# Attention from transposed scores, with the maximum's subtraction and the low parts on GpSimd

## What was changed

The keys and no longer the queries are projected, in the second block, and kept; the queries (the transposed tokens with a constant added) are split there, stored to DRAM and loaded back in the third block. Scores are made with the keys on the partitions, so that the probabilities come out as the weights of the last product and are not transposed. The maximum of each query is kept as a running maximum over the chunks, folded, and brought to a row by TensorE transposes once per group of 256 queries (8 chunks, each of 256 queries and 512 keys in four tiles of 128). GpSimd subtracts that row from each chunk ahead of Exp, and takes the low part of the probabilities; ScalarE does Exp twice, once into the high part. A column of ones in the values gives the sum of the probabilities. The loops are written out, with no hardware loop.

```diff
-CPT = S // CH
-CPB = 2 * CPT
-NB = NT // 2
-HPC = CH // BANK
-EXP_LAG = 5
-T_LAG = 6
+KPC = CH // GW
+CPU = NT // KPC
+NCH = NG * CPU
+RING = 10
+SHIFT_LAG = 8
+EXP_LAG = 9
+PV_LAG = 10
+VO = D + 2
+VW = VO + D
+SIDE = 0.0625
...
+        def key_half(pe, f, par, half):
+            if half == 0:
+                pe.wait_ge(xt_lo, f + 1)
+                pe.wait_ge(q_read, f + 1)
             i = 0
             for k in range(KD):
                 hi, lo = (a[:, k, half * P:(half + 1) * P] for a in (a_hi, a_lo))
+                for left, right in passes(hi, lo, st_hi[:, par, k, :], st_lo[:, par, k, :]):
+                    mm = nc.tensor.matmul(ps_x[:, half, :], left, right, start=i == 0, stop=i == 3 * KD - 1)
                     i += 1
+            mm.then_inc(k_ready, 1)
+        def key_high(act, f, half):
+            act.wait_ge(k_ready, f * KD + KD)
+            nc.scalar.activation(key_hi[:, half, bass.ds(f * GW, GW)], ps_x[:, half, :], ACT.Identity,
+                                 bias=k_bias[:, half:half + 1]).then_inc(k_high, 1)
+        def key_low(dve, f, half):
+            dve.wait_ge(k_high, f * KD + KD)
+            toks = bass.ds(f * GW, GW)
+            nc.vector.scalar_tensor_tensor(key_lo[:, half, toks], ps_x[:, half, :], k_bias[:, half:half + 1],
+                                           key_hi[:, half, toks].bitcast(F32), ALU.add, ALU.subtract).then_inc(k_low, 1)
+        def query_copies(act, f):
+            act.wait_ge(xt_ready, f + 1)
+            after(act, q_split, f)
+            after(act, q_stored, 32 * f)
+            nc.scalar.activation(qs_hi[:], ps_x[:], ACT.Identity, bias=side[:])
+            nc.scalar.activation(qx[:], ps_x[:], ACT.Identity, bias=side[:]).then_inc(q_read, 1)
+        def query_low(pool, f):
+            pool.wait_ge(q_read, f + 1)
+            after(pool, q_stored, 32 * f)
+            nc.gpsimd.tensor_tensor(qs_lo[:], qx[:], qs_hi[:].bitcast(F32), ALU.subtract).then_inc(q_split, 1)
 
         def xn_transposes(pe, f):
             pe.wait_ge(xn_ready, f + 1)
+            after(pe, k_low, f * KD)
...
         def xn_low(dve, f, par):
-            dve.wait_ge(xt_hi, f + 1)
+            dve.wait_ge(q_read, f + 1)
...
+                    def store_queries(f):
+                        sp.wait_ge(q_split, f + 1)
+                        for part, tile in enumerate((qs_hi, qs_lo)):
+                            sp.dma_start(q_dram[bass.ds(f, 1), part].rearrange("o p k w -> p (o k) w"), tile[:].bitcast(F32)).then_inc(q_stored, 16)
...
-                    def keep(f, par):
-                        after_both(pool, xt_lo, f + 1, pool_const, 4)
-                        nc.gpsimd.tensor_copy(xn_hi[:, :, bass.ds(f * GW, GW)], st_hi[:, par].bitcast(F32))
-                        nc.gpsimd.tensor_copy(xn_lo[:, :, bass.ds(f * GW, GW)], st_lo[:, par].bitcast(F32)
-                                              ).then_inc(kept, 1)
                     def body(j):
                         for p in range(2):
                             if there(2 * j + p + 1, NG):
-                                keep(2 * j + p + 1, 1 - p)
+                                query_low(pool, 2 * j + p + 1)
...
                             if more:
                                 values_gates(f, 1 - p)
-                            else:
-                                pe.wait_ge(kept, 1)
                                 for half in range(KD):
-                                    query_half(0, half, ps_x[:, half, :])
+                                    key_half(pe, f, 1 - p, half)
...
                                 xn_high(act, f, 1 - p)
+                                query_copies(act, f)
...
+                                13: lambda: more and key_low(dve, f, 0),
+                                14: lambda: more and key_low(dve, f, 1),
...
+                    def load_queries(u):
+                        after(sp, scores, CPU * (u - 1))
+                        sp.wait_ge(q_stored, 32 * (u + 1))
+                        for part, tile in enumerate((q_hi, q_lo)):
+                            sp.dma_start(tile[:, u % 2].bitcast(F32), q_dram[u, part]).then_inc(q_loaded[u % 2], 16)
...
+                    sp.wait_ge(y_done, NG)
+                    sp.wait_ge(ex_ready, NG * GT * NE)
+                    load_queries(0)
+                    load_queries(1)
...
+                    def score(s, bank):
+                        u, c = divmod(s, CPU)
+                        for b in range(BANK // GW):
+                            tile = c * KPC + bank * (BANK // GW) + b
+                            keys = slice(tile * P, (tile + 1) * P)
+                            i = 0
+                            for k in range(KD):
+                                for left, right in passes(key_hi[:, k, keys], key_lo[:, k, keys], q_hi[:, u % 2, k, :], q_lo[:, u % 2, k, :]):
+                                    mm = nc.tensor.matmul(ps_s[:, s % 2, bank * BANK + b * GW:bank * BANK + (b + 1) * GW], left, right,
+                                                          start=i == 0, stop=i == 3 * KD - 1)
+                                    i += 1
                         return mm
 
+                    def weigh(v, half):
+                        u, c = divmod(v, CPU)
+                        pe.wait_ge(plo_done, 2 * v + half + 1)
+                        for b in range(BANK // GW):
+                            tile = c * KPC + half * (BANK // GW) + b
+                            for t in range(GT):
+                                cols = slice((half * (BANK // GW) + b) * GW + t * P, (half * (BANK // GW) + b) * GW + (t + 1) * P)
+                                hi, lo = p_hi[:, v % 2, cols], p_lo[:, v % 2, cols]
+                                nc.tensor.matmul(ps_w[:, t, 0:VO], hi, vals[:, tile, 0:VO], start=tile == 0, stop=False)
+                                nc.tensor.matmul(ps_w[:, t, 0:D], hi, vals[:, tile, VO:VW], start=False, stop=False)
+                                mm = nc.tensor.matmul(ps_w[:, t, 0:VO], lo, vals[:, tile, 0:VO], start=False, stop=tile == NT - 1)
                         mm.then_inc(pv_done, 1)
 
+                    def turn_maxima(u):
+                        pe.wait_ge(folded, u + 1)
+                        after(pe, row_ready, u)
+                        for t in range(GT):
+                            tr = nc.tensor.transpose(ps_m[:, 1, t * P:(t + 1) * P], high[:, t * P:(t + 1) * P], ident[:])
+                        tr.then_inc(turned, 1)
+                    def spread_maxima(u):
+                        pe.wait_ge(wide_ready, u + 1)
+                        for t in range(GT):
+                            tr = nc.tensor.transpose(ps_m[:, 0, t * P:(t + 1) * P], high_wide[:, t, :], ident[:])
+                        tr.then_inc(shift_there, 1)
...
+                    for s in range(NCH + PV_LAG):
+                        v = s - PV_LAG
+                        if s < NCH:
+                            if s % CPU == 0:
+                                pe.wait_ge(q_loaded[s // CPU % 2], 32 * (s // CPU // 2 + 1))
+                            after(pe, a_done, s - 1)
+                            score(s, 0)
+                        if s % CPU == 1 and CPU < s <= NCH + 1:
+                            spread_maxima(s // CPU - 1)
+                        if s < NCH:
+                            score(s, 1).then_inc(scores, 1)
+                        if v >= 0:
+                            if v % CPU == 0:
+                                after(pe, o_read, v // CPU)
+                            weigh(v, 0)
+                            weigh(v, 1)
+                        if s % CPU == 0 and 0 < s <= NCH:
+                            turn_maxima(s // CPU - 1)
...
+                    for s in range(NCH + PV_LAG + 1):
+                        e = s - EXP_LAG
+                        if 0 <= e < NCH:
+                            act.wait_ge(shifted, e + 1)
+                            after(act, pv_done, 2 * (e - 1))
+                            nc.scalar.activation(p_hi[:, e % 2], ring[:, e % RING], ACT.Exp, scale=0.1)
+                            nc.scalar.activation(ring[:, e % RING], ring[:, e % RING], ACT.Exp, scale=0.1).then_inc(exp_done, 1)
+                        if s < NCH:
+                            act.wait_ge(scores, s + 1)
+                            after(act, plo_done, 2 * (s - RING + 1))
+                            after(act, b_done, s - 1)
+                            nc.scalar.activation(ring[:, s % RING], ps_s[:, s % 2], ACT.Tanh)
+                            nc.scalar.activation(th[:, s % 2], ps_s[:, s % 2], ACT.Tanh, scale=0.5).then_inc(tanh_done, 1)
+                        u, c = divmod(s - PV_LAG, CPU)
+                        if c == CPU - 1 and 0 <= u < NG:
+                            act.wait_ge(rinv_ready, u + 1)
+                            after(act, y_ready, GT * u)
+                            for t in range(GT):
```

(115 more changed lines are left out.)

407 lines of the change are left out of this document (113 added, 294 removed).

## What the kernel has to compute

```python
x = L0_attn_x                                    # [1, 4096, 256], float32
xn = _layernorm(x, axis=-1)
# attention
q = xn @ Wq.T + bq;  k = xn @ Wk.T + bk;  v = xn @ Wv.T + bv
qk = q @ k.T                                     # [4096, 4096]
theta = 0.5 + 0.2 * sigmoid(qk) + 0.15 * tanh(qk) + 0.1 * relu(qk)
s = (softmax(theta, axis=-1) @ v) @ Wo.T + bo
# gated part: top 2 of 8 experts, each a 256x256 linear layer
gates = softmax(xn @ gate_w.T + gate_b);  top_gates, top_idx = top_k(gates, 2)
g = silu(sum over the two experts of top_gates * (expert_w[e] @ xn + expert_b[e]))
out = x + s * g
```

## The kernel as it stood

| what | before |
|---|---|
| time, median of 3 runs | 1112.38 us |
| the profiled execution's span | 1110.2 us |
| PE (TensorE) busy | 1081.8 us (97%), 5932 matmuls |
| DVE (VectorE) busy | 876.8 us (79%) |
| ACT (ScalarE) busy | 644.6 us (58%) |
| POOL (GpSimd) busy | 104.0 us (9%), 161 instructions |
| attention, first to last score matmul | 249.0 to 1075.0 us |
| granted TensorE clock | 1.00 from 50 to 1000 us |

### Its profile

The page is one execution under the profiler, slowest core; times in us unless marked ns, Lnnn a source line. Parts: engine busy times, 40 slices in busy tenths (PEclk is TensorE's granted clock), DMA queues, the critical chain, the costliest instruction groups (busy, mean ns, idle before and its releaser), DMA issues.

```text
span 1110.2 us, 18144 instructions
## 1 busy us (share of the span) xinstructions
PE 1081.8 (97%) x5932; PEld 921.6 (83%) x5932; DVE 876.8 (79%) x1641; ACT 644.6 (58%) x951; POOL 104.0 (9%) x161
## 2 busy tenths in 40 slices
PE   5999999998999999999999999999999999999997
PEld 4778888886888888888888888888888888888886
DVE  6878888879887877778777878778887777877883
ACT  3122222216666676766676666676667666676663
POOL 3120000000010000000000000000001010000001
PEclk9999999999999999999999999999999999999999
DMA  8011111000000000000000000000000000000000
GB/s 285 19 39 38 38 38 38 29 20 29 1 15 15 29 14 14 14 15 14 14 14 14 14 14 14 14 14 14 14 14 14 14 17 16 23 14 14 15 15 10
DMA packets 28139, 28.13 MB, mean 25 GB/s; under 512 B 2747, under 2 KB 27860, under 8 KB 27860
## 3 DMA queue, kind: packets, MB, share of 16 engines
q1 hardware_dynamic: 26752, 26.75, 7.6%
q10 hardware_dynamic: 1364, 1.08, 0.3%
HBM read 19.44 MB, written 8.39 MB: 25 GB/s over the span
## 4 chain that ended last, share of the span: by engine, by line
issue 76%; PE 17%; POOL 4%; DVE 2%; DMA 1%; POOLq 0%; ACT 0%; SPq 0%; DVEq 0%; ACTq 0%
PE ps_e L523 13%; PE ps_v L497 2%; POOL att L1061 1%; POOL att L1058 1%; POOL g_sb L1064 1%; PE ps_x L185 1%; DMA wk_sb<-in_wk 1%; DVE stats L267 0%; PE ps_a L323 0%; DVE acc L693 0%; PE ps_y L512 0%; PE ps_v L505 0%; PE ps_b L323 0%; DVE eb_rows L403 0%; DVE st_lo L197 0%
## 5 line engine op out<-in xcount | busy, mean ns | idle before, releaser
L897 PE MATMUL ps_o<-vals,p_hi 128*128 128x512 f32 x1024 | 379.7, 405 | 3.2 <-DVE p_lo L989 3.1
L899 PE MATMUL ps_o<-vals,p_lo 128*128 128x256 f32 x1024 | 286.0, 279 | 0.0
L1005 DVE SCALAR_TENSOR_TENSOR th<-ps_s,r_cur,th 128x1024 f32<-128x1024 f32 x128 | 164.3, 1284 | 100.6 <-ACT tz L980 100.6
L940 ACT CAST p_hi<-ps_t 128x512 fp32r<-128x512 f32 x256 | 148.5, 588 | 138.2 <-PE ps_o L899 131.6
L897 PEld LDWEIGHTS ps_o<-vals,p_hi 128*128 128x128 f32 x1024 | 192.4, 188 | 42.8 <-DVE p_lo L989 4.6
L989 DVE TENSOR_TENSOR p_lo<-ps_t,p_hi 128x512 fp32r<-128x512 f32 x256 | 176.9, 691 | 63.6 <-ACT p_hi L940 62.7
L870 PE MATMUL ps_s<-xn_hi,q_hi 128*128 128x512 f32 x512 | 201.3, 393 | 4.1 <-DVE th L1005 4.1
L870 PE MATMUL ps_s<-xn_hi,q_lo 128*128 128x512 f32 x512 | 201.9, 394 | 0.0
L870 PE MATMUL ps_s<-xn_lo,q_hi 128*128 128x512 f32 x512 | 201.2, 393 | 0.0
L978 ACT ACTIVATE th<-ps_s,r_cur 128x1024 f32<-128x1024 f32 x128 | 142.8, 1116 | 96.7 <-PE ps_s L870 96.7
L899 PEld LDWEIGHTS ps_o<-vals,p_lo 128*128 128x128 f32 x1024 | 193.4, 189 | 4.8
(11 more groups left out here) (148 smaller groups left out, 1010.3 us busy)
## 6 DMA issues: line engine op xcount, KB each, us to landing
silu_gate_scratch<-g_sb SPq DMA_DIRECT2D x16, 256.0 KB, 2.2
x_in<-in_x SPq DMA_DIRECT2D x32, 128.0 KB, 2.1
g_in<-silu_gate_scratch SPq DMA_DIRECT2D x32, 128.0 KB, 2.1
out_y<-g_sb SPq DMA_DIRECT2D x32, 128.0 KB, 1.7
x_in<-in_x SPq DMA_DIRECT2D x14, 256.0 KB, 2.8
x_all<-in_x SPq DMA_DIRECT2D x3, 1024.0 KB, 14.5
ew<-in_expert_t SPq DMA_DIRECT2D x2, 1024.0 KB, 9.4
x_all<-in_x ACTq DMA_DIRECT2D x1, 1024.0 KB, 6.5
```

The costliest lines, as they stand in the source:

```text
L897: nc.tensor.matmul(o[:], hi, vals[:, key_tile, :], start=first and b == 0, stop=False, skip_group_check=True)
L899: mm = nc.tensor.matmul(o[:, 0:D], lo, vals[:, key_tile, 0:D], start=False, stop=end, skip_group_check=True)
L940: nc.scalar.copy(p_hi[:, half], ps_t[:, half]).then_inc(hi_done, 1)
L1005: nc.vector.scalar_tensor_tensor(th[:, k % 2], ps_s[:, k % 2], r_cur[:, par, 2:3], th[:, k % 2], ALU.max, ALU.add).then_inc(a_done, 1)
```

## Forecast, written ahead of the run

The prediction took a serial ring through GpSimd and the Exps to bound attention, 1006 us, 145 more than before. Sum: 1112 + 145 + 51 (second block) + 8 (setup, first score) = 1316 us, range 1270 to 1370.

## On the chip

The kernel now needs 19.8% more time.

The changed kernel takes 1332.61 us, the median of 4 runs (1331.63 to 1333.23); the kernel before took 1112.34 us beside it, where one of its four runs, of 2226.64 us, was a slow one and is left out of the ratio (the other three: 1112.08 to 1112.38). The ratio is 1.198, with a 95% interval of 1.196 to 1.199. Its profiled execution has a span of 1329.8 us.

The account below looks back on a forecast made before the run.

Parts of the forecast that it names:

- a ring in the attention: Attention: GpSimd's low part, its next subtraction and two Exps wait on each other in a circle, 7.45 us per chunk, 954 us.
- with drain: Attention of the kernel before: TensorE bounds it, 861 us for 128 chunks, put at 6.6 us each with drain.
- a line through 737 ns for 256 elements and 2379 ns for 1024: GpSimd in the attention: durations taken as linear in elements, giving 1.28 us for 512.
- The chunk's sum: Attention: Exps 2.2, low part 2.57, subtraction 2.38 and two handoffs 0.3 us make 7.45 us per chunk.
- filling and draining: Attention's ends: some 40 us to fill eight chunks ahead of the first subtraction, 12 us to drain.
- the final multiply and adds on GpSimd (2.3 us a tile) hide under the Exps: Attention, finishing of each tile: GpSimd's 2.3 us a tile run during ScalarE's Exps.
- The second block: Key projection adds 1.4 us, the transposes' wait for key low parts 2.0 us: 15 x 3.4 = 51 us together.
- The longer setup and the way to the first score: Outside the main loops: longer setup, VectorE's end and the load of queries before the first score give 8 us.
- GpSimd simply has too much work: Rival named in the follow-ups, attention: GpSimd is too slow in any order, so reordering leaves time within 15 us of 1333.

## Review

### Why the prediction was right

The forecast was slower, 1316 us with a range of 1270 to 1370 us, and the kernel took 1332.6 us. Its mechanism was a ring in the attention: GpSimd takes the low part of a chunk before it subtracts the maximum for the next, the low part waits for both Exps of its chunk, and the next Exps wait for that subtraction.

**The main cause.** That ring sets the chunk, at 7.00 us, where TensorE would need 5.8 us (48 matmuls, 0.12 us apart) and the kernel before took 6.5 us (128 chunks, first to last score matmul 826 us; the prediction's 6.6 "with drain" is 861 / 128 = 6.7, and nothing in its sum rests on it). It holds the two Exps with their handoffs, 2.1 us, and GpSimd's low part and subtraction, 4.9 us. With nothing but the two swapped in GpSimd's order, the kernel took 1248.0 in place of 1332.6 us. With the second Exp left out, on an engine that is busy for 44% of the span, the plain chunk fell to 6.07 us and the kernel to 1243.2 us. The attention as a whole takes 1013.6 us and took 861.2 us, 152 of the 220 us. The order alone is worth 85 of these; the other 68 us stay when the ring is open, and have another cause (see "Beyond the ring").

**GpSimd's durations.** The prediction drew a line through 737 ns for 256 elements and 2379 ns for 1024, and held for the new shapes: 1280 ns for 512 elements, measured 2.52 us for two, and 2.38 us for the subtraction. In the Trainium skill, "GPSIMD Engine Reference" (3.1 Elementwise) puts a two-input float32 operation on GpSimd at about twice VectorE's time. The trace agrees: in the kernel before, the same 128x1024 subtraction, the low part of the expert weights, took 2379 ns on GpSimd and 1206 ns on VectorE.

**The chunk's sum.** It was put at 7.45 us, and two errors nearly cancel in it. The two Exps with handoffs were 2.5 us in the sum and measure 2.1 us, so that the plain chunk is 7.00 us. The other way, three chunks of eight are longer. A group measures 5 x 7.00 + 2 x 8.13 + 9.3 = 60.6 us, which is 7.57 us a chunk; filling and draining take the other 44 of 1013.6 us, where 52 were forecast. That the sum came so near is in part luck.

**The step that failed: "the final multiply and adds on GpSimd (2.3 us a tile) hide under the Exps".** They don't: the three operations behind a subtraction last until 1.2 us after the Exps are done, the first stretched from 0.74 to 1.72 us because VectorE holds it up. Spread over three chunks each, they gave back 30.0 us.

**The group's end.** The prediction had no term for the row of maxima, and a chunk of each group is 2.3 us longer for it: one part is the subtraction's wait for the row, 1.2 or 1.4 us, the other a pair of low parts stretched from 2.5 to 3.5 us. Both go with GpSimd and VectorE holding each other up: VectorE's fold of the maxima, on the way to that row, took 2.37 us in place of 0.69 us, and these 1.7 us are more than the wait. In a faster ring the wait grows. With GpSimd's order turned it was 4.5 to 6.6 us, 81 us in all, and doing the work behind the maximum one chunk later besides (lags and ring each one more) took the time from 1248.0 to 1204.6 us.

**The second block.** It was put at 51 us, 15 groups of 1.4 us of key projection and 2.0 us of wait for key low parts behind VectorE's accumulations, and measures 50.8 us, with a wait of 1.84 us. With the low parts taken three accumulations earlier the wait is 0.29 us and the kernel takes 1307.2 us. The longer setup and the way to the first score were 8 us in the forecast and measure 8.0 and 8.4 us, 16.4 in all: here the forecast was 8 us short, as much as in the whole attention (7 us). In the second of them TensorE waits for VectorE's last sums and then for the loads of the split queries.

**Beyond the ring.** With GpSimd's order turned the attention still took 929.0 us, 68 us over the 861.2 us before. There the limit is GpSimd itself: from its first subtraction on it was busy for 806 us or waited for the row of maxima, 81 us, and for almost nothing else. At plain durations its work would be 700 us, by an estimate from its shortest common durations (2.52 us for two low parts, 2.39 us for a subtraction, 0.74 us for an operation of the finishing); the other 107 us or so are stretching while VectorE has its turns. With the row's wait cut to 22.5 us the kernel took 1204.6 us, GpSimd was busy for 823 of 843 us, and the stretching had grown to some 124 us. So "GpSimd simply has too much work" is wrong as an account of the ring's 7.00 us, and right for what comes next.

**Open.** No variant came below 1204 us, and none took stretching away. With the low parts back on VectorE the kernel took 1247.5 us, with a longer wait at each group's end and VectorE nearly full. What the transposed form would take with neither the wait nor the stretching is not shown.

### What to carry to other kernels

When work moves to an idle engine, write down its program order beside what each of its instructions waits for, and add up every circle that closes from one iteration to the next; busy shares of 44% and 58% of the span hid it here, and a change of order alone was worth 85 us. Then compare what is left with the engine's own work in that stage, at the durations that it has beside a busy neighbour. If an engine produces for the stage before and consumes from the stage behind, let it produce first. Work that falls due once in a while (the finishing, a row of maxima) goes into gaps of the circle one small piece at a time, and needs its own slack in the lags.

### What the runs showed of the hardware

**GpSimd and VectorE take turns when VectorE reads two operands from SBUF.** In the changed kernel, timeline of VectorE around GpSimd's subtraction of 828.57 to 830.95 us, and in the chunks beside it:

```profile
823.28 1.78 DVE L984 SCALAR_TENSOR_TENSOR ring<-ring,th 128x1024 f32<-128x1024 f32 x1
...
829.14 2.37 DVE L967 TENSOR_TENSOR high<-high 128x512 f32<-128x512 f32 x1
...
839.97 1.27 DVE L984 SCALAR_TENSOR_TENSOR ring<-ring,th 128x1024 f32<-128x1024 f32 x1
```

The adding pass takes 1.22 us in the kernel with the low parts on VectorE while GpSimd is idle. Here it takes 1.27 us where it meets the last 0.2 us of a subtraction, 1.78 us where it meets 0.7 us of one, and 2.9 us where it meets 1.8 us. The fold of 512 elements took 2.37 us here and 0.69 us in the kernel with the low parts on VectorE, where GpSimd was idle. In each case it ends nearly a plain duration after GpSimd's instruction does: the pass 1.1 us after it, the fold 0.56 us (830.95 to 831.51 us). A copy with one SBUF operand can be held up too: the one that widens the maxima, 0.29 us at its shortest, took 0.90 us in the median of its 16 times. It goes the other way as well: the finishing's first operation, 0.74 us, took 1.72 us while VectorE's pass ran. Passes that read one operand from PSUM kept to 1.21 to 1.23 us throughout. The Trainium skill, "SBUF — State Buffer" (SBUF: two separate sides), calls the port pair that the two engines share an exclusive lock, taken for a whole instruction, and by a VectorE operation with two SBUF inputs too where GpSimd's reads SBUF, as all of GpSimd's here do. The durations above agree: blocked first, then nearly in full. The wait is inside the instruction's length and not in the idle time before it, so only the mean beside the shortest shows it (2006 ns against 1.22 us).

**TensorE's clock after a pause.** After 8.25 us of idle time ahead of the first score, the 256-column matmuls started 0.21 us apart from 316.5 to 320.4 us, and 0.12 us apart from 320.6 us on. The granted clock of 316 to 320 us was 0.50, the level of 1.2 GHz; 0.12 us is the spacing at 2.4 GHz. Over stretches of 100 us between 400 and 1200 us it was 0.92 to 0.98, where it was 1.00 before. Ahead of its products with the values TensorE was idle for 106 us in all until GpSimd's low parts were there, so it is not what sets the pace in the ring; what the lower clock costs was not measured by itself.
